# A transformer kernel whose instruction order comes from a planner: two corrections to the planner's costs

## The chip, the cores and the metric

The program runs on the 8 cores of one Trainium2 chip, one launch, with no exchange between the cores. Four cores share a batch element: each of the four computes the whole first block for its batch element (1,024 tokens) and two of the eight 128-token tiles of the second block. The metric is the device time of the slowest core in microseconds (us), the median of several executions.

## The reference

Two blocks on x of shape (2, 1024, 128), all in float32.

```
xn = layernorm(x)
x  = x + attn0(xn) + ffn0(xn)      # attn0: 4 transformer layers; ffn0: xn @ (W + low-rank) + b
xn = layernorm(x)
x  = x + attn1(xn) + ffn1(xn)      # attn1: 16 heads of 64; ffn1: 8 experts, top 2, and a shared one

attn0, per layer:  h = h + softmax(mask(scores * 8**-0.5)) v Wo + bo    # 16 heads of 8
                   h = h + gelu(ln(h) W1 + b1) W2 + b2                 # inner size 512
scores = q k' + rel_shift((q + u) r')                                  # causal
```

## The kernel before

The first block is four layers of causal attention with 16 heads of 8 and an MLP. Tokens are cut into four chunks `c` of 256 queries, heads into four groups `g` of four, so there are 4 x 4 x 4 = 64 attention units (`UNITS`). Stage one is these units with the layer work between them; stage two is the second block.

The work is a list of named steps. A unit consists of these steps:

- `A` (lines 1025 and 1030 on TensorE, 1390 or 1393 on VectorE): scores of a low-precision split of 48 rows, written queries by keys into one of three `bank` buffers of PSUM, from which VectorE takes the row maximum. There are 640 A steps. Of them 576 put one or two plain products in a bank; 64 have two heads with a diagonal block, and then each product (line 1025) is followed by a mask product of the full array (line 1030). The 48 rows lie at partition 0 for even heads and at 64 for odd heads.
- `M` and `M2`: the maxima are transposed (line 1039), negated and split, and two DMAs put them as extra rows beside the queries.
- `B` (lines 1059 and 1063, ScalarE line 871): scores again, keys by queries, 114 rows, for 128 keys and four heads into one of two `scores` buffers, then the exponential. There are 320 B steps.
- `PV` (line 1077): the four heads' products with the values, 9 columns of the array each, at array columns 0, 32, 64 and 96. There are 320 PV steps; they lag B by up to `PBUF` = 4.
- `E`, `T`: the context is copied out by ScalarE (line 878), transposed and divided by its sum.

Between the units of a chunk and those of the same chunk a layer later stand `X`, `O`, `N2`, `L2`, `F1` (line 1105), `F2` (line 1114), `N1`, `L1`, `Q`, `KV`, the split `S1` to `S2R` and the DMAs `SW` and `SR`.

TensorE is used in differently shaped pieces. A steps use 48 of 128 rows, so two of them on different halves of the rows; PV steps use four narrow column pieces; everything else in stage one uses the whole array.

The order of all steps on all engines is written out before the program is built. `make_plan` (line 219) lists the steps with the time of each part on its engine, their dependences and the ring of buffers that they take; `in_order` (line 159) places them one by one. At each turn it takes, of the steps whose predecessors are placed, the one with the smallest key: its earliest start in the model (`first_start`) less a head start per kind (`HEAD_START`), rounded to `TICK` = 0.02 us; ties go by `URGENCY`, where the smaller number goes first (A 1.42, B 1.89, PV 3.32). Every engine then executes its own parts in this one order, and waits on semaphores where data or a buffer is late. Bank buffers are handed out in the order of the list as well. So a planner's time is never a time on the chip; it decides only what stands before what.

The model limits A by the ring of three banks, B by the ring of two score buffers, and lets A run at most `AHEAD` = 6 units ahead of B. Stage two is planned by a second call of `in_order` with its own list, in which `S` (line 1218) and `CV` (line 1242) use half of the rows or of the columns of the array.

Of the kernel before, what the change touches and what calls it, by code (L numbers as in the profile page):

```python
# [20 lines left out]
ACT = mybir.ActivationFunctionType  # L21
# [4 lines left out]
NB, S, D = 2, 1024, 128  # L26
CPB = CORES // NB
NT = S // P
TPC = 2
# [51 lines left out]
def keys_of(u):  # L81

    return (UNITS[u][1] + 1) * TPC
# [7 lines left out]
def a_items(c):  # L91


    out = []
    for x in range(TPC):
        keys = (c * TPC + x + 1) * P
        rest = max(keys - BANK, 0)
        for k0, w in ((0, rest), (rest, keys - rest)):
            n = min(BANK // w, GH // 2) if w else 0
            if n == 2:  # L100
                out += [(x, (y, y + 2), k0, w, k0 == rest) for y in range(2)]
            if n == 1:
                out += [(x, (r,), k0, w, k0 == rest) for r in range(GH)]
    return out
# [51 lines left out]
              "XT": -0.33, "UP": 0.03, "DN": -0.19, "ROUTE": -0.75, "WT": -0.07, "Y": -0.29}  # L156


def in_order(todo, size):

    placed, free, held, order = {}, {}, {ring: [] for ring in size}, []
    after = {}

    def first_start(name):
        _, parts, deps, ring = todo[name]
        t = max([placed[d] + delay for d, delay in deps], default=0.0)
        t = max(t, free.get(parts[0][0], 0.0))
        if ring and parts[0][0] == "PE" and len(held[ring]) >= size[ring]:  # L170
            t = max(t, held[ring][-size[ring]])
        return t

    names = {}
    for name, (_, _, deps, _) in todo.items():
        missing = {d for d, _ in deps}
        names[name] = len(missing)
        for d in missing:
            after.setdefault(d, []).append(name)
    can = [n for n, m in names.items() if not m]  # L180
    def key(name, t):

        t -= HEAD_START.get(name[0], 0.0) + (FIRST if name[1:2] == (0,) and name[0] in FIRST_STEPS else 0.0)
        return round(t / TICK), URGENCY.get(name[0], todo[name][0]), t

    open_m, banked = {}, 0
    while can:

        blocked = open_m and banked - min(open_m.values()) >= NBANK
        name = min((n for n in can if not (blocked and todo[n][3] == "bank")), key=lambda n: key(n, first_start(n)))  # L190
        _, parts, _, ring = todo[name]
        t = first_start(name)
        for i, (engine, time) in enumerate(parts):
            t = max(t, free.get(engine, 0.0))
            if ring and engine == "PE" and len(held[ring]) >= size[ring]:
                t = max(t, held[ring][-size[ring]])
            t = free[engine] = t + time
            t += .2
            if ring and i and parts[i - 1][0] == "PE":
                held[ring].append(t)  # L200
        if ring and parts[-1][0] == "PE":
            held[ring].append(t + 1.0)
        placed[name] = t
        order.append(name)
        if name[0] == "M":
            open_m[name[1]] = banked
        if name[0] == "M2":
            del open_m[name[1]]
        banked += ring == "bank"
        can.remove(name)  # L210
        for n in after.get(name, ()):
            names[n] -= 1
            if not names[n]:
                can.append(n)
    assert len(order) == len(todo)
    return order


def make_plan():
# [3 lines left out]
    def step(name, urgency, parts, deps=(), ring=None):  # L223

        todo[name] = (urgency, parts, [d if isinstance(d[0], tuple) else (d, 0.0) for d in deps], ring)

    def mm(n, passes=4):
        return n * passes / 2400
# [29 lines left out]
    for c in range(NC):  # L258
        u = .01 * c
# [7 lines left out]
    pvs = []  # L267
    for u, (l, c, g) in enumerate(UNITS):
        k = l * NC + c
        items = a_items(c)  # L270
        for i, (x, heads, k0, w, diagonal) in enumerate(items):
            n = len(heads)
            deps = [last_a] if last_a else []
            if i == 0:
                deps += [(("SR", k, LEAD_STEPS - 1), 2.2)]
                if c == 0 and g == 0 and l < 2:
                    deps += [(("POSR", (POS_FIRST, POS_LAST[1])[l]), 2.4)]
            if i == 0 and u >= ABUF:
                deps += [("M", u - ABUF)]
            if i == 0 and u >= AHEAD:  # L280
                deps += [(("B", u - AHEAD, 0), -99.0)]
            last_a = (("A", u, i), -99.0)
            step(("A", u, i), 3, [("PE", mm(n * w, 1 + 0.5 * (n > 1 and diagonal))), ("DVE", n * w / 960 + .07)],
                 deps, "bank")
        step(("M", u), 0, [("DVE", .12), ("PE", .11)], [(("A", u, i), .1) for i in range(len(items))], "bank")
        step(("M2", u), 0, [("DVE", .6), ("DGE", 1.1)], [("M", u)])
        for st in range(keys_of(u)):
            full = st < keys_of(u) - 1
            deps = [(("M2", u), 2.4), (("SR", k, len(READ_STEPS) - 1), 2.2)] + ([(("POSR", POS_LAST[0]), 2.4)] if u == 0 else []) if st == 0 else []
            deps += [(last_b, -99.0)] if last_b else []  # L290
            deps += [pvs[-PBUF]] if len(pvs) >= PBUF else []
            last_b = ("B", u, st)
            step(last_b, 2, [("PE", (.45 if full else .23) + .22 * (st >= keys_of(u) - TPC)),
                             ("ACT", .92 if full else .5)], deps, "scores")
            deps = [last_b] + ([(pvs[-1], -99.0)] if pvs else []) + ([("E", u - 1)] if st == 0 and u else [])
            pvs.append(("PV", u, st))
            step(pvs[-1], 1, [("PE", .49 if full else .28)], deps)
        step(("E", u), 0, [("ACT", .28)], [pvs[-1]] + ([("T", u - 2)] if u >= 2 else []))
        step(("T", u), 1, [("PE", .22), ("DVE", .3)], [("E", u)], "bank")
        if g < NG - 1:  # L300
            continue
        step(("X", k), 0, [("PE", .22), ("ACT", .28)], [("T", u)] + ([("O", k - 2)] if k >= 2 else []), "bank")
        step(("O", k), 0, [("PE", mm(256)), ("DVE", 1.0), ("Pool", .9)], [("X", k), ("NB1", k)], "bank")
        step(("N2", k), 0, [("DVE", .55)], [("O", k)])
        step(("NB2", k), 1, [("Pool", .75)], [("N2", k)])
        step(("L2", k), 0, [("PE", .22), ("ACT", .45)], [("N2", k)] + ([("F1", k - 2)] if k >= 2 else []), "bank")
        step(("F1", k), 0, [("PE", mm(1024)), ("ACT", 4.2)], [("L2", k)] + ([("F2", k - 1)] if k else []), "scores")
        step(("F2", k), 0, [("PE", mm(1024)), ("DVE", 1.0), ("Pool", .9)],
             [("F1", k), ("NB2", k)] + ([("G1", x) for x in range(NC)] if l == LAYERS - 1 else []), "bank")
        if l < LAYERS - 2 and c == NC - 1:  # L310
            step(("W", l + 2), 4, [("DGE", 1.7)], [("F2", k)])
        if l < LAYERS - 1:
            before(k + NC, ("F2", k), 0)
        else:
            step(("NR", k), 0, [("DVE", .55)], [("F2", k)])
            step(("RT", k), 0, [("PE", .22), ("ACT", .28)], [("NR", k)], "bank")
# [21 lines left out]
    for i in range(NP1 // 2):  # L338
        step(("QP", i), 3.5, [("PE", mm(512)), ("ACT", .5)], [("OWT",)], "bank")
    step(("OWR",), 8, [("PE", mm(1024)), ("DVE", .4)], rts + [("OWT",)], "bank")  # L340
    order = in_order(todo, {"bank": NBANK, "scores": 2})


# [22 lines left out]
    for j in range(NHC):  # L366
        deps = [("WT",)] + [("EX", NP1 - 1, 1)] + ([("UP", j - 1)] if j else []) + ([("DN", j - 2)] if j >= 2 else [])
# [4 lines left out]
        if j >= MOE_BUF:  # L372
            step(("ML", j), 0, [("DGE", .5)], [("DN", j - MOE_BUF)])
    return order + in_order(todo, {"bank": NBANK - 1}) + [("OUT",)]


PLAN = make_plan()

BANKED = ("A", "M", "T", "X", "O", "L2", "F2", "L1", "Q", "KV", "G0", "LW", "G1", "RT", "KP", "VP", "QP",
# [1270 lines left out]
```

## Time and profile before

| what | us |
|---|---|
| median of 3 runs | 968.03 |
| lowest, highest | 967.29, 968.68 |
| profiled execution: span of its slowest core | 960.7 |
| spans of the 8 cores | 955.0 to 960.7 |
| TensorE busy in the span | 851.5 (89%) |
| VectorE busy | 633.3 (66%) |
| ScalarE busy | 501.9 (52%) |
| GpSimd busy | 121.9 (13%) |

The profile was taken in an execution of its own, of which the span is shown, from the first to the last instruction of the slowest core; no other time was recorded for that execution. The timed median is 7.3 us longer than this span, for what lies around the instructions. "PE busy" is a union of modelled instruction lengths: a matmul counts as busy until its modelled end, also where the next one waits. The distance from the start of one matmul to the start of the next tells more than the busy share.

Lines of TensorE to know: L1025 and L1030 are A, L1059 and L1063 are B, L1077 is PV. Of VectorE, L1390 is the masked maximum of an A step and L1393 the plain one. `wall` and `xn` rows are layer work.

### The profile page before, as it was taken

The numbers are of one execution on the slowest core, as the hardware profiler recorded it, in microseconds if no ns is written. First come the engines' busy times: TensorE is split into PE (matmuls) and PEld (weight loads), VectorE is DVE, ScalarE is ACT, GpSimd is POOL, SyncE is SP. The second block draws the span as 40 slices with busy tenths as digits, with TensorE's granted clock in tenths as the row PEclk, the third lists the DMA queues.
The fourth block names the chain that finished last, engine by engine and source line by source line (L and its number), as shares of the span: only waits on it lengthen the run. The fifth ranks groups of instructions, "written<-read, shape, count | busy, mean of one in ns | idle before, by whom it ended". The sixth has DMA issues, their size and how long they took to land.

```text
span 960.7 us, 19111 instructions; the slowest of 8 cores (955.0 to 960.7 us)
## 1 busy us (share of the span) xinstructions
PE 851.5 (89%) x7208; PEld 474.4 (49%) x7208; DVE 633.3 (66%) x1912; ACT 501.9 (52%) x727; POOL 121.9 (13%) x168
## 2 busy tenths in 40 slices
PE   2238699999999999999999999999999999888998
PEld 1214254445445545454565444546444476555576
DVE  5324757787777787867678877687788624366532
ACT  1112155666455656655666665456755673465622
POOL 3120101021101230201013111101100001000000
PEclk9555679999998999999999999999999999999999
DMA  9662641211121032201212303140020201000020
GB/s 180 87 135 44 126 116 27 51 33 44 27 51 46 2 100 51 63 14 31 47 46 62 88 2 75 34 132 1 27 51 2 78 2 56 1 2 1 2 77 17
DMA packets 58605, 48.75 MB, mean 51 GB/s; under 512 B 7484, under 2 KB 53714, under 8 KB 58130
## 3 DMA queue, kind: packets, MB, share of 16 engines
q1 hardware_dynamic: 58514, 47.53, 21.4%
q8 instruction: 58, 0.95, 0.4%
q14 instruction: 33, 0.27, 0.1%
HBM read 35.93 MB, written 9.62 MB: 47 GB/s over the span
## 4 chain that ended last, share of the span: by engine, by line
PE 71%; DVE 13%; DMA 6%; ACT 4%; issue 4%; SPq 2%; POOL 0%; DVEq 0%; ACTq 0%
PE bank L1025 14%; PE scores L1059 13%; PE ctxb L1077 12%; DVE bank L1390 4%; PE bank L1114 4%; PE scores L1105 3%; PE scores L1063 3%; DMA p_scr<-parts 2%; PE bank L1030 2%; DMA scr<-parts 2%; PE scores L1218 2%; PE bank L1085 2%; PE bank L1242 2%; SPq L657 2%; PE bank L997 1%
## 5 line engine op out<-in xcount | busy, mean ns | idle before, releaser
L871 ACT ACTIVATE prob<-scores 128x1024 f32<-128x1024 f32 x320 | 295.0, 938 | 245.9 <-PE scores L1059 162.2
L1390 DVE CUSTOM_DVE_ANT_0 bank<-bank,amask 128x512 f32<-128x512 f32 (+1 forms) x384 | 249.0, 691 | 46.8 <-PE bank L1025 43.9
L1025 PE MATMUL bank<-kst,qst 48*128 48x512 bf16 (+3 forms) x768 | 201.1, 341 | 32.4 <-DMA kst<-scr 16.7
L1059 PE MATMUL scores<-qst,kst 114*128 114x256 bf16 (+1 forms) x1280 | 202.8, 267 | 4.7 <-DMA qst<-nm 4.4
L1077 PE MATMUL ctxb<-prob,vst 128*9 128x256 f32 (+1 forms) x2560 | 173.7, 360 | 0.2
L1059 PEld LDWEIGHTS scores<-qst,kst 114*128 114x128 bf16 x1280 | 113.9, 99 | 67.6 <-issue 40.9
L1025 PEld LDWEIGHTS bank<-kst,qst 48*128 48x128 bf16 x768 | 54.8, 93 | 162.0 <-issue 81.1
L1393 DVE TENSOR_REDUCE mxb<-bank 128x2 f32<-128x256 f32 (+2 forms) x192 | 109.1, 596 | 17.2 <-PE bank L1025 16.4
L1063 PE MATMUL scores<-bmask,identb 128*128 128x128 bf16 x512 | 84.7, 223 | 0.0
L1077 PEld LDWEIGHTS ctxb<-prob,vst 128*9 128x9 f32 x2560 | 43.8, 89 | 64.2 <-issue 41.9
L785 POOL TENSOR_SCALAR vare<-mv 128x2 f32<-128x2 f32 x40 | 10.4, 259 | 446.7 <-DVE mv L1303 446.6
L1393 DVE TENSOR_REDUCE mxa<-bank 128x2 f32<-128x256 f32 (+1 forms) x64 | 35.3, 557 | 39.6 <-PE bank L1030 39.2
L1390 DVE DVE_READ_ACCUMULATOR2_ANT mxa<- 128x1 f32 x384 | 54.4, 142 | 0.0
L1063 PEld LDWEIGHTS scores<-bmask,identb 128*128 128x128 bf16 x512 | 51.2, 100 | 0.8 <-issue 0.3
L968 PE MATMUL bank<-ident,xn 128*128 128x128 f32 x72 | 15.7, 303 | 33.6 <-DVE xn L1308 31.7
L1114 PE MATMUL bank<-wall,hid 128*128 128x128 f32 x256 | 38.4, 313 | 2.6 <-DVE mxa L1390 0.8
L1313 DVE TENSOR_TENSOR h<-bank,h 128x256 f32<-128x256 f32 x32 | 13.6, 424 | 39.3 <-PE bank L1114 32.3
L1114 PEld LDWEIGHTS bank<-wall,hid 128*128 128x128 f32 x256 | 35.9, 224 | 6.3 <-issue 4.5
L878 ACT ACTIVATE osb<-ctxb 128x256 f32<-128x256 f32 x64 | 24.5, 383 | 18.6 <-PE ctxb L1077 18.5
L1105 PE MATMUL scores<-x2t,wall 128*128 128x256 f32 x128 | 31.6, 389 | 2.8 <-ACT x2t L820 2.3
L794 POOL TENSOR_TENSOR h<-h,vb 128x256 f32<-128x256 f32 x32 | 23.3, 728 | 81.5 <-DVE xn L1308 75.9
L598 POOL TENSOR_TENSOR w<-w,parts 128x768 f32<-128x768 f32 x14 | 23.0, 1643 | 70.9 <-ACT parts L857 70.9
(195 smaller groups left out, 1061.5 us busy)
## 6 DMA issues: line engine op xcount, KB each, us to landing
scr<-parts SPq DMA_DIRECT2D x16, 576.0 KB, 4.2
qst<-scr SPq DMA_DIRECT2D x32, 192.0 KB
qst<-scr SPq DMA_DIRECT2D x64, 64.0 KB
kst<-scr SPq DMA_DIRECT2D x128, 32.0 KB
wall<-in_moe SPq DMA_DIRECT2D x14, 256.0 KB, 2.7
wall<-in_wall SPq DMA_DIRECT2D x4, 832.0 KB, 5.3
kst<-p_scr SPq DMA_DIRECT2D x16, 128.0 KB
qst<-scr SPq DMA_DIRECT2D x64, 32.0 KB
```

Source lines behind the costliest of these rows:

```text
L598: eng.tensor_tensor(w3[:, buf], w3[:, buf], parts[:, buf, :, 0], ALU.subtract).then_inc(s(f"rest1_{buf}"), 1)
L794: pool.tensor_tensor(h[:, span(k), :], h[:, span(k), :], row, ALU.add).then_inc(s("bias_added"), 1)
L871: act.activation(prob[:, e % PBUF, :, 0:w], scores[n % 2][:, :, 0:w], ACT.Exp, scale=SCALE0).then_inc(s("scores_free"), 1)
L878: act.activation(osb[:, u % 2, :], ctxb[:, 0:CW], ACT.Copy).then_inc(s("context_out"), 1)
L1025: mm = pe.matmul(out, qst[row:row + BLOCK, c, g, r % 2, r // 2, x * P:(x + 1) * P], kst[row:row + BLOCK, l % 2, r % 2, g * GH // 2 + r // ...
L1059: mm = pe.matmul(scores[n % 2][:, r, 0:w], kst[0:KMAX, l % 2, r % 2, g * GH // 2 + r // 2, st * P:(st + 1) * P], qst[0:KMAX, c, g, r % 2, ...
L1063: mm = pe.matmul(scores[n % 2][:, r, 0:P], identb[:, :], bmask[:, :], start=False, stop=True)
L1077: mm = pe.matmul(ctxb[32 * r:32 * r + HD0 + 1, CW - w:CW], vst[:, l % 2, st, g * GH + r, :], prob[:, n % PBUF, r, 0:w], start=(st == 0), s ...
L1105: mm = pe.matmul(scores[n % 2][:, m, :], wall[:, k // NC % 2, W1 + m * P:W1 + (m + 1) * P], x2t[:, k % 2, :], start=True, stop=True)
L1114: mm = pe.matmul(b[:, x * P:(x + 1) * P], hid[:, m, x * P:(x + 1) * P], wall[:, k // NC % 2, W2 + m * P:W2 + (m + 1) * P], start=(m == 0), ...
L1390: ins = dve.tensor_tensor_reduce(b[:, 0:w], b[:, 0:w], amask[:, BANK - w:BANK], 1.0, NEG, ALU.add, ALU.max, out)
L1393: ins = dve.tensor_reduce(out, b[:, 0:n * w].rearrange("p (h t) -> p h t", h=n), AX_X, ALU.max)
```

## The change

The change touches the planner alone. `in_order` remembers which shape of the array the last TensorE step used: `TILED` gives 2 to A, 1 to PV, 2 to S, 3 to CV, and everything else has 0. Where a step's first part is on TensorE and its shape differs from the remembered one, 0.1 us (`RETILE`) is added to its earliest start, and so to its key; the same 0.1 us is added as it is placed. Besides, durations in the first list are altered:

- A on VectorE: 0.603 us for 512 columns becomes 0.853 us for a masked one and 0.688 us for a plain one. A on TensorE: two-headed steps with a mask get 0.25 us a head instead of half a pass.
- B on ScalarE: 0.92 becomes 1.02 us, and 0.5 becomes 0.6 us. B on TensorE changes by 0.01 us.
- PV on TensorE: 0.49 becomes 0.43 us, and 0.28 becomes 0.22 us.
- E on ScalarE: 0.28 becomes 0.38 us.

No instruction is added, removed or altered. What can differ is the order of the steps on each engine, and which bank a step gets.

```diff
--- before.py
+++ after.py
@@ -156,12 +156,16 @@
               "XT": -0.33, "UP": 0.03, "DN": -0.19, "ROUTE": -0.75, "WT": -0.07, "Y": -0.29}
 
 
+TILED = {"A": 2, "PV": 1, "S": 2, "CV": 3}
+RETILE = 0.1
+
+
 def in_order(todo, size):
 
 
 
     placed, free, held, order = {}, {}, {ring: [] for ring in size}, []
-    after = {}
+    after, tiling = {}, [0]
 
     def first_start(name):
         _, parts, deps, ring = todo[name]
@@ -169,6 +173,8 @@
         t = max(t, free.get(parts[0][0], 0.0))
         if ring and parts[0][0] == "PE" and len(held[ring]) >= size[ring]:
             t = max(t, held[ring][-size[ring]])
+        if parts[0][0] == "PE" and TILED.get(name[0], 0) != tiling[0]:
+            t += RETILE
         return t
 
     names = {}
@@ -192,6 +198,10 @@
         t = first_start(name)
         for i, (engine, time) in enumerate(parts):
             t = max(t, free.get(engine, 0.0))
+            if i and engine == "PE" and TILED.get(name[0], 0) != tiling[0]:
+                t += RETILE
+            if engine == "PE":
+                tiling[0] = TILED.get(name[0], 0)
             if ring and engine == "PE" and len(held[ring]) >= size[ring]:
                 t = max(t, held[ring][-size[ring]])
             t = free[engine] = t + time
@@ -280,7 +290,8 @@
             if i == 0 and u >= AHEAD:
                 deps += [(("B", u - AHEAD, 0), -99.0)]
             last_a = (("A", u, i), -99.0)
-            step(("A", u, i), 3, [("PE", mm(n * w, 1 + 0.5 * (n > 1 and diagonal))), ("DVE", n * w / 960 + .07)],
+            step(("A", u, i), 3, [("PE", mm(n * w, 1) + .25 * n * (n > 1 and diagonal)),
+                                    ("DVE", n * w / 960 + (.32 if diagonal and n == 1 else .155))],
                  deps, "bank")
         step(("M", u), 0, [("DVE", .12), ("PE", .11)], [(("A", u, i), .1) for i in range(len(items))], "bank")
         step(("M2", u), 0, [("DVE", .6), ("DGE", 1.1)], [("M", u)])
@@ -290,12 +301,12 @@
             deps += [(last_b, -99.0)] if last_b else []
             deps += [pvs[-PBUF]] if len(pvs) >= PBUF else []
             last_b = ("B", u, st)
-            step(last_b, 2, [("PE", (.45 if full else .23) + .22 * (st >= keys_of(u) - TPC)),
-                             ("ACT", .92 if full else .5)], deps, "scores")
+            step(last_b, 2, [("PE", (.44 if full else .22) + .23 * (st >= keys_of(u) - TPC)),
+                             ("ACT", 1.02 if full else .6)], deps, "scores")
             deps = [last_b] + ([(pvs[-1], -99.0)] if pvs else []) + ([("E", u - 1)] if st == 0 and u else [])
             pvs.append(("PV", u, st))
-            step(pvs[-1], 1, [("PE", .49 if full else .28)], deps)
-        step(("E", u), 0, [("ACT", .28)], [pvs[-1]] + ([("T", u - 2)] if u >= 2 else []))
+            step(pvs[-1], 1, [("PE", .43 if full else .22)], deps)
+        step(("E", u), 0, [("ACT", .38)], [pvs[-1]] + ([("T", u - 2)] if u >= 2 else []))
         step(("T", u), 1, [("PE", .22), ("DVE", .3)], [("E", u)], "bank")
         if g < NG - 1:
             continue
```

## Rows read from the trace of the kernel before

**Rows 1.** The page's busy time of each engine, share of the span, instructions.
```profile
PE 851.5 (89%) x7208; PEld 474.4 (49%) x7208; DVE 633.3 (66%) x1912; ACT 501.9 (52%) x727; POOL 121.9 (13%) x168
```

**Rows 2.** The chain of work that ended last: its shares by engine, then by line.
```profile
PE 71%; DVE 13%; DMA 6%; ACT 4%; issue 4%; SPq 2%; POOL 0%; DVEq 0%; ACTq 0%
PE bank L1025 14%; PE scores L1059 13%; PE ctxb L1077 12%; DVE bank L1390 4%; PE bank L1114 4%; PE scores L1105 3%; PE scores L1063 3%; DMA p_scr<-parts 2%; PE bank L1030 2%; DMA scr<-parts 2%; PE scores L1218 2%; PE bank L1085 2%; PE bank L1242 2%; SPq L657 2%; PE bank L997 1%
```

**Rows 3.** Busy time by stretch: start, end and length, each engine, clock, DMA share, GB/s.
```profile
0.00:150.00 150.00, 83.55 (x500) 45.20 (x504) 75.97 (x237) 37.55 (x53) 27.29 (x46) 0.69 0.57 110
150.00:750.00 600.00, 573.79 (x5244) 298.47 (x5241) 459.88 (x1403) 357.73 (x468) 89.21 (x111) 0.99 0.18 44
750.00:786.00 36.00, 35.57 (x380) 21.36 (x381) 16.03 (x47) 26.46 (x33) 0.93 (x2) 1.00 0.15 53
786.00:961.00 175.00, 158.55 (x1090) 109.38 (x1089) 81.46 (x229) 80.12 (x174) 4.43 (x9) 0.99 0.07 21
```

**Rows 4.** TensorE alone in order of time, 560 to 566: start, length, operation.
```profile
560.32 0.39 PE L1025 MATMUL bank<-kst,qst 48*128 48x512 bf16 x1
560.64 0.28 PE L1059 MATMUL scores<-qst,kst 114*128 114x256 bf16 x1
...
561.16 0.27 PE L1059 MATMUL scores<-qst,kst 114*128 114x256 bf16 x1
561.27 0.22 PE L1063 MATMUL scores<-bmask,identb 128*128 128x128 bf16 x1
561.42 0.60 PE L1025 MATMUL bank<-kst,qst 48*128 48x512 bf16 x3
561.95 1.05 PE L1077 MATMUL ctxb<-prob,vst 128*9 128x256 f32 x16
562.94 0.64 PE L1025 MATMUL bank<-kst,qst 48*128 48x512 bf16 x2
563.51 0.23 PE L1059 MATMUL scores<-qst,kst 114*128 114x128 bf16 x1
...
563.93 0.22 PE L1063 MATMUL scores<-bmask,identb 128*128 128x128 bf16 x1
564.08 0.39 PE L1025 MATMUL bank<-kst,qst 48*128 48x512 bf16 x1
564.40 0.61 PE L1059 MATMUL scores<-qst,kst 114*128 114x256 bf16 x4
564.94 0.39 PE L1025 MATMUL bank<-kst,qst 48*128 48x512 bf16 x1
565.26 0.62 PE L1077 MATMUL ctxb<-prob,vst 128*9 128x256 f32 x8
565.81 0.39 PE L1025 MATMUL bank<-kst,qst 48*128 48x512 bf16 x1
```

**Rows 5.** VectorE alone in order of time, 499 to 501.
```profile
499.61 0.73 DVE L1390 CUSTOM_DVE_ANT_0 bank<-bank,amask 128x512 f32<-128x512 f32 x1
500.26 0.14 DVE L1390 DVE_READ_ACCUMULATOR2_ANT mxa<- 128x1 f32 x1
500.26 0.73 DVE L1390 CUSTOM_DVE_ANT_0 bank<-bank,amask 128x512 f32<-128x512 f32 x1
500.91 0.14 DVE L1390 DVE_READ_ACCUMULATOR2_ANT mxa<- 128x1 f32 x1
```

**Rows 6.** ScalarE alone in order of time, from 504.
```profile
504.88 1.94 ACT L871 ACTIVATE prob<-scores 128x1024 f32<-128x1024 f32 x2 [2.51 <-PE scores L1059]
```

**Rows 7.** Who waited for whom, 150 to 786: total, times, longest.
```profile
PEld bank L1025 <- issue: 75.5, 276, 0.6
PEld bank L1025 <- DVE mxa L1390: 16.2, 41, 1.1
PEld scores L1059 <- ACT prob L871: 10.6, 44, 0.4
```

## The prediction

> **What bounds the kernel now.** I read the page's busy line first [rows 1]: TensorE 89% of the span, VectorE 66%, ScalarE 52%. The chain of waits says the same: 71% of it is TensorE, VectorE has 13%, DMA 6% [rows 2]. Then I cut the span into stretches [rows 3]. From 0 to 150 us the chunks of the first layer come through splits and DMAs one after another: TensorE is busy 83.55 of 150 us at a mean clock of 0.69, and no order of steps can do much about a DMA that is awaited. From 150 to 786 TensorE is busy 609.4 of 636 us (573.79 + 35.57) at a clock of 0.99, VectorE 475.9 (75%), ScalarE 384.2 (60%). From 786 to 961 is the second block. The change plays in the middle stretch.
>
> A busy share of TensorE is no measure of how well it is used, so next comes its own sequence of starts [rows 4]. A matmul of 256 columns in bf16 is followed 0.11 us later by the next one (561.16 to 561.27), so 512 columns are worth about 0.215 us. But an A step of 512 columns is followed by B or PV only after 0.32 us (560.32 to 560.64, 564.08 to 564.40, 564.94 to 565.26). A mask of 128 columns should take 0.06 us and is followed by A after 0.15 (561.27 to 561.42, 563.93 to 564.08). Two PV steps take 0.99 us (561.95 to 562.94) and a single one 0.55 (565.26 to 565.81), so a further PV costs 0.44, and 0.11 of the 0.55 belongs to leaving PV. Each time the shape of the array changes, some 0.09 to 0.11 us pass in which no new matmul starts; each time it stays, nothing is lost. I take 0.095, which is the middle of the most frequent kinds of pairs over the whole trace. Ten changes stand between 560.32 and 565.81: 0.95 of 5.49 us.
>
> The Trainium skill has the same thing in "TensorEngine Tiling (Array Packing)", section "Tiling Modes": a change of the tiling mode drains TensorE. The trace agrees, with 0.09 to 0.11 us a change.
>
> Over all TensorE rows up to 786 us, from the first A step at 64.3 us on, I count 1,209 changes of shape, 1,090 of them after 150 us: 104 us of 636. The starts with columns at full rate and 0.095 for each change fill 571 of the 636 us; 64 us is true waiting. So TensorE is 90% full in this stretch, and one sixth of that is draining. 75.5 us of the weight loader's idle time ahead of A steps that ended with nothing the trace can name, 276 times 0.27 us [rows 7], is mostly this drain and the stream in front of it.
>
> **The change, part by part.**
>
> 1. *The 0.1 us in the key.* Of the 1,209 changes, 192 lie within the 64 two-headed A steps with masks, three in each, and no order removes them. The list that the kernel before writes has 1,002 between its steps (the 15 left over come from masked two-headed steps, which end in the full array's shape): 411 runs of A for 640 A steps, 261 runs of PV for 320, 331 runs of the rest. In that list every kind competes at an equal start, A wins ties, then B, and PV comes last, which gives the A, PV, A, B pattern of [rows 4]. With 0.1 us on the key, five ticks, a step of the present shape goes first whenever it could start as early as another. After a B the other score buffer is mostly free: a B and a PV and two A need 2 x 0.215 + 0.44 + 0.44 = 1.31 us of TensorE and three or four changes, while ScalarE needs 0.92 us for the exponential [rows 6]. So pairs B B and PV PV come into reach; PV may lag by four, so it can wait for its pair. Against this stands the ring of three banks: an A step occupies VectorE for 0.65 us (499.61 to 500.26 to 500.91 [rows 5]) and TensorE for 0.215, so A steps can go in a row only after VectorE has caught up. Runs of A would go from a mean of 1.56 to perhaps 1.7 (376 runs), PV from 1.23 to 1.7 (188), the rest from 331 to about 290. That is 854 changes, 148 fewer. These run lengths are my judgement, the softest number here. 148 x 0.095 = 14.1 us, all on the engine that sets the end. Bounds: 0.095 x 350 = 33 us, if all three kinds go in pairs (320 A + 160 PV + 170 others = 650); and -6 us, see the third rival.
>
> 2. *A steps side by side.* In [rows 4] three A steps take 561.42 to 561.95, 0.53 us: less the change 0.43, which is two lengths of 0.215, not three. Even and odd heads use different halves of the rows and two of the three ran together. Over the trace 261 pairs of A matmuls follow each other directly; 64 lie within a plain two-headed step on the same rows, and of the other 197, 112 (0.57) start under 10 ns apart. 35 more adjacent A steps would give 35 x 0.57 x 0.2 = 4.0 us. Bounds: 0, if the third bank is always late, and 91 x 0.57 x 0.2 = 10.4 us with 320 runs.
>
> 3. *Times of VectorE and ScalarE.* The planner now holds a masked A for 0.853 us on VectorE and the exponential for 1.02 us. As the time from start to finish these are right: 0.65 + 0.14 = 0.79 and more [rows 5], and 1.94 us for two exponentials is 0.92 for the first and 1.02 for the last [rows 6]. As the time until the engine takes the next one they are too long, by 0.2 and 0.1 us. The gain: it no longer places A on a bank that is still being read. Such waits of A's weight load for the masked maximum are 16.2 us [rows 7]. They are partly a lack of banks, and I take a quarter of them, 4 us. The cost: 384 x 0.2 = 77 us of VectorE time that isn't there, which brings VectorE in the plan (470 us for A, about 147 for the rest up to the end of stage one) near TensorE (551 us of work and some 85 of changes), so that the plan believes in two bounds where the chip has one. Bounds: +16 us, all such waits gone, to -14 us (third rival).
>
> 4. *PV at 0.43 for 0.49, E at 0.38.* 0.44 in the trace, so nearer the truth; sixteenths of a step in the key. Nothing, with 2 us to either side.
>
> 5. *What other engines take back.* The same VectorE and ScalarE work would stand in a stretch that is about 20 us shorter: VectorE goes from 75% to 77%. And groups make the work of the other two engines come in bursts. Three A in a row hand VectorE 3 x 0.65 = 1.95 us at once, two B hand ScalarE 1.94 us. I take back 5 us; between 0 and 19 us (waiting up from 10% to 13% of 636).
>
> 6. *Stage two.* 50 changes of shape in 175 us, 4.8 us, and the plan's other durations are as before. Nothing, with 3 us to either side. The start, to 150 us, hangs on DMAs; nothing, with 3 us to either side, as one late split there shifts all that follows.
>
> Sum: 14.1 + 4.0 + 4 - 5 = 17 us less. The profiled span of 960.7 us would become 943.7, and with the 7.3 us by which the timed median of 968.03 exceeds that span, 951 us.
>
> **The rivals.**
>
> *Grouping works far better.* B and PV in pairs nearly everywhere, 650 changes between steps: 33 us, 10 for A side by side, less about 12 taken back: 31 us, so 937. For it: ScalarE is only 60% busy and the two score buffers allow it. Against it: a greedy choice at each turn sees only what can start now, and an exponential that isn't finished can't be grouped.
>
> *The gain turns into waits.* The changes fall by 150 but VectorE and ScalarE get bursts, and TensorE waits 13 to 16 us more for a bank or a finished exponential: 968, no difference. For it: B's loads already wait 10.6 us for exponentials [rows 7]. Against it: 64 us of waiting in 636 leave air, and pieces of up to four PV are buffered. The Trainium skill warns of it in "TensorEngine Tiling (Array Packing)", section "PSUM Bottleneck": faster matmuls don't speed up emptying PSUM. In [rows 5] it is 0.65 us for emptying against 0.215 for filling.
>
> *The too long VectorE time pulls the A steps apart.* If the plan sees VectorE as its bound, a bank comes free every 0.85 us, A stands alone, with one B or one PV (0.44 + 0.1) and little more between two. With 500 runs of A for 411, PV and the rest staying at 230 and 330, there are 1,060 changes: 58 x 0.095 = 5.5 us more. 89 neighbouring pairs of A are lost, 89 x 0.57 x 0.2 = 10 us. A late A also means late maxima, so B of the next unit waits; another 3 us, against 4 us of bank waits saved. Slower by 14 us: 982. It decides from about 440 runs of A on, when PV and the rest don't group. For it: 617 us of VectorE in the plan against 636 of TensorE. Against it: where VectorE is short, time on TensorE is free in the plan, and B or PV group then.
>
> **How the numbers follow.** The forecast (944 to 962) gets 0.54, strong grouping (932 to 944) 0.14, gain turned into waits (around 968) 0.10, A pulled apart (972 to 990) 0.22. The runs of the kernel before lie within 0.07% of their median, and I take 0.2% (2 us) as the least that counts as a difference. Faster: 0.54 + 0.14 + 0.01 = 0.69. Same: 0.08. Slower: 0.22 + 0.01 = 0.23. For 8 times in 10 I leave out the lowest 0.06 and the highest 0.13: 934 to 978. The likeliest case alone is 944 to 962.
>
> **What would show it.** In the profile after, the same TensorE window as in [rows 4] should show x16 rows of L1077 and L1059 x8 more often, with fewer starts of new shapes: under 1,080 changes in all (about 1,060). The idle time of A's weight loads that no wait explains should fall from 75.5 us towards 65. The busy line should keep VectorE and ScalarE in microseconds and raise their share. The end of stage one should come at about 770 for 786, and stage two should last 175 us as before. The forecast is wrong if changes of shape stay above 1,150, if A after A becomes rarer than 261, or if waits of TensorE for L1390, L1393 or L871 rise by more than 10 us.

## The result and the profile after

The changed kernel takes 1,067.7 us, the kernel before 968.2 us in the same session: 99.5 us more. The ratio on record is 1.104 (95% interval 1.102 to 1.106). The forecast was 951 us, the range 934 to 978. It was wrong in sign and far outside the range. Some executions fall into a slower state of the chip, whatever the kernel, and every time and ratio below is taken from the other executions alone.

The page of the changed kernel, its slowest core: span and busy times, then the span in 40 slices (busy tenths, and the granted clock of TensorE in tenths), then the chain that ended last, by engine and by line. Line numbers are 11 higher than before, so L1036 is the product of A, L1041 its mask, L1070 and L1074 are B, L1088 is PV, L1401 and L1404 are A's maxima on VectorE, L1050 is M.

```profile
span 1065.2 us, 19118 instructions; the slowest of 8 cores (1055.9 to 1065.2 us)
PE 906.7 (85%) x7208; PEld 498.2 (47%) x7208; DVE 631.7 (59%) x1912; ACT 502.9 (47%) x731; POOL 121.1 (11%) x168
...
PE   1258488998999999889999897999898889978998
PEld 1224254612555552155565413465554435745576
DVE  4427356697256679833667796246668772356632
ACT  1103245501677670056767501577764646355642
...
PEclk8657678955999996589999955999999989999999
...
PE 57%; DVE 23%; DMA 6%; ACT 5%; issue 5%; SPq 2%; POOL 1%; DVEq 0%; ACTq 0%
```

The work is the same: VectorE 631.7 us and ScalarE 502.9 us answer to 633.3 and 501.9 [rows 1]. But VectorE and ScalarE now take turns. In slices 9 and 10, 16 and 17, 24 and 25 VectorE stands at 9 and then 6 to 8, ScalarE at 0 or 1, and there TensorE's clock is 5 or 6; in between ScalarE is at 5 to 7, and VectorE, which starts at 2 or 3 right after the first two of them, only comes up to 7. The chain has moved from TensorE (71% [rows 2]) to VectorE (13% before, 23% now).

By stretch of the changed kernel, columns as in [rows 3]:

```profile
0.00:150.00 150.00, 73.37 (x446) 42.93 (x447) 68.28 (x211) 34.11 (x49) 26.48 (x46) 0.70 0.58 110
150.00:894.00 744.00, 678.54 (x5701) 349.05 (x5699) 484.32 (x1483) 387.82 (x512) 92.06 (x117) 0.87 0.14 38
894.00:1065.00 171.00, 154.82 (x1070) 106.20 (x1062) 79.14 (x218) 81.00 (x170) 2.58 (x5) 0.99 0.08 22
```

Stage one ends at 894 instead of 786; stage two takes 171 us instead of 175. All of the loss is in the middle stretch, 744 us instead of 636, at a mean clock of 0.87 instead of 0.99.

Three times in it there are nearly only A steps. The same core, the first and second of these stretches, with the stretch between them and the third:

```profile
204.00:252.00 48.00, 43.92 (x168) 12.47 (x166) 45.33 (x118) 5.30 (x7) 3.29 (x2) 0.62 0.15 37
252.00:400.00 148.00, 137.10 (x1321) 80.35 (x1321) 83.47 (x276) 96.38 (x128) 23.55 (x30) 0.93 0.15 40
400.00:450.00 50.00, 43.33 (x124) 10.63 (x123) 47.67 (x136) 1.54 (x3) 1.65 (x3) 0.57 0.06 14
600.00:654.00 54.00, 46.67 (x157) 12.08 (x155) 50.81 (x144) 5.38 (x9) 1.65 (x3) 0.61 0.09 20
```

In 48 us TensorE starts 168 matmuls where the stretch after it has 1,321 in 148 us. Its busy time of 43.92 us hides this, because each matmul is booked with its modelled length. VectorE is full (45.33 of 48), ScalarE has 7 instructions. In order of time, TensorE, VectorE and ScalarE of the same core:

```profile
214.97 8.34 PE L1036 MATMUL bank<-kst,qst 48*128 48x512 bf16 x14 [0.37 <-DVE mxb L1404]
223.46 8.56 PE L1036 MATMUL bank<-kst,qst 48*128 48x384 bf16 x15 [0.15 <-DVE mxa L1401]
...
255.18 0.80 PE L1050 MATMUL bank<-ident,mxa 128*8 128x128 f32 x3 [0.86 <-DVE mxa L1410]
...
226.38 0.73 DVE L1401 CUSTOM_DVE_ANT_0 bank<-bank,amask 128x512 f32<-128x512 f32 x1
227.03 0.14 DVE L1401 DVE_READ_ACCUMULATOR2_ANT mxa<- 128x1 f32 x1
227.03 0.73 DVE L1401 CUSTOM_DVE_ANT_0 bank<-bank,amask 128x512 f32<-128x512 f32 x1
...
259.77 1.02 ACT L882 ACTIVATE prob<-scores 128x1024 f32<-128x1024 f32 x1 [49.10 <-PE scores L1070]
```

14 A products take 8.34 us, 0.6 each, which is VectorE's pace (0.65 for a masked one of 512 columns, less for plain and narrower ones), not TensorE's 0.215. M, which several finished units had been waiting for, comes only at 255.18, and ScalarE gets its first exponential after 49.10 us of nothing. The written order says the same: between two M steps stand runs of 68, 68 and 67 A steps. A waits for a bank that is freed two A steps ahead of the end of VectorE's queue; M begins on VectorE, so its earliest start is the end of that queue, less a head start of 0.28. Once the model believes VectorE to be the bound, A has the smaller key each time, until `AHEAD` forbids the next one. (This is read from the code; x3 below tests it.) Without M there is no B, and without B nothing else for TensorE.

Who waited for whom in the changed kernel, 150 to 894:

```profile
ACT prob L882 <- PE scores L1070: 174.1, 85, 49.1
PEld bank L1036 <- DVE mxa L1401: 70.9, 138, 0.8
PEld bank L1036 <- DVE mxb L1404: 47.7, 116, 1.0
ACT prob L882 <- PE scores L1074: 47.5, 52, 2.4
PEld bank L1036 <- issue: 33.5, 119, 0.8
PEld scores L1070 <- ACT prob L882: 9.7, 29, 0.7
```

And three rows of the kernel before, 150 to 786, which [rows 7] leaves out:

```profile
ACT prob L871 <- PE scores L1059: 138.1, 116, 6.6
ACT prob L871 <- PE scores L1063: 73.7, 78, 3.2
PEld bank L1025 <- DVE mxb L1393: 6.4, 21, 0.5
```

A's weight loads waited 16.2 us for the masked maximum in [rows 7] and wait 70.9 now; for the plain one they waited 6.4 and wait 47.7. The idle time ahead of them that ended with nothing the trace names fell from 75.5 to 33.5 us: the changes of shape did become fewer.

From the starts of all TensorE rows, with columns at full rate, up to 0.095 us for each change of shape and the rest as waiting, the stretch from 150 us to the last PV divides so:

| us | before | after | difference |
|---|---|---|---|
| columns at the full clock | 468.3 | 477.9 | +9.6 |
| more for columns at the lower clock | 5.9 | 66.8 | +60.9 |
| changes of shape (1,088 and 688) | 102.7 | 64.4 | -38.3 |
| waiting | 58.5 | 134.7 | +76.2 |
| sum | 635.4 | 743.8 | +108.4 |

So the change did what it says, 400 changes of shape fewer. The 38 us for them are this count times the price taken from the trace before; the trace after bears the price out at full clock. In these rows A products of 512 columns, two side by side, are followed by PV or B after 0.32 us, as in [rows 4], and the groups of B and PV are longer:

```profile
308.04 0.39 PE L1036 MATMUL bank<-kst,qst 48*128 48x512 bf16 x2
308.36 1.05 PE L1088 MATMUL ctxb<-prob,vst 128*9 128x256 f32 x16
309.35 0.39 PE L1036 MATMUL bank<-kst,qst 48*128 48x512 bf16 x2
309.67 0.72 PE L1070 MATMUL scores<-qst,kst 114*128 114x256 bf16 x5
```

The other three lines of the table grew by 147 us. The second line is not all loss of its own: in the A-only stretches VectorE sets the pace and a slower matmul is hidden. Of the 66.8 us, 41.2 are columns of A, 25.6 of everything else. So the lines are a book-keeping of the trace, and not four causes that were each tried alone.

### The profile page after: what moved, and what is told of

It reads as the page before. It is cut to its first block, busy times and chain, and to the rows that moved or that the text cites. A ratio compares the mean times of both kernels' runs of the same rounds, so it can differ in the third digit from the quotient of the medians.

```text
span 1065.2 us, 19118 instructions; the slowest of 8 cores (1055.9 to 1065.2 us)
## 1 busy us (share of the span) xinstructions
PE 906.7 (85%) x7208; PEld 498.2 (47%) x7208; DVE 631.7 (59%) x1912; ACT 502.9 (47%) x731; POOL 121.1 (11%) x168
## 4 chain that ended last, share of the span: by engine, by line
PE 57%; DVE 23%; DMA 6%; ACT 5%; issue 5%; SPq 2%; POOL 1%; DVEq 0%; ACTq 0%
PE scores L1070 11%; PE ctxb L1088 10%; DVE bank L1401 9%; PE bank L1036 8%; DVE mxb L1404 6%; PE scores L1116 3%; PE bank L1125 3%; SPq L668 2%; PE bank L1041 2%; DMA p_scr<-parts 2%; PE scores L1074 2%; ACT prob L882 2%; DMA scr<-parts 2%; PE scores L1229 2%; DMA qst<-nm 2%
## 5 line engine op out<-in xcount | busy, mean ns | idle before, releaser
L882 ACT ACTIVATE prob<-scores 128x1024 f32<-128x1024 f32 x320 | 289.4, 937 | 254.3 <-PE scores L1070 195.7
L1401 DVE CUSTOM_DVE_ANT_0 bank<-bank,amask 128x512 f32<-128x512 f32 (+1 forms) x384 | 247.7, 693 | 56.7 <-PE bank L1036 54.8
L1036 PE MATMUL bank<-kst,qst 48*128 48x512 bf16 (+3 forms) x768 | 239.5, 394 | 44.4 <-DMA kst<-scr 17.4
L1070 PE MATMUL scores<-qst,kst 114*128 114x256 bf16 (+1 forms) x1280 | 208.1, 278 | 18.5 <-DMA qst<-nm 13.6
L1088 PE MATMUL ctxb<-prob,vst 128*9 128x256 f32 (+1 forms) x2560 | 159.7, 367 | 0.7 <-ACT prob L882 0.4
L1070 PEld LDWEIGHTS scores<-qst,kst 114*128 114x128 bf16 x1280 | 123.9, 102 | 70.2 <-issue 28.8
L1036 PEld LDWEIGHTS bank<-kst,qst 48*128 48x128 bf16 x768 | 57.8, 96 | 202.5 <-DVE mxa L1401 72.2
L1404 DVE TENSOR_REDUCE mxb<-bank 128x2 f32<-128x256 f32 (+2 forms) x192 | 105.9, 594 | 23.5 <-PE bank L1036 23.3
L1088 PEld LDWEIGHTS ctxb<-prob,vst 128*9 128x9 f32 x2560 | 53.3, 90 | 73.8 <-issue 29.3
L1074 PE MATMUL scores<-bmask,identb 128*128 128x128 bf16 x512 | 85.4, 224 | 0.0
L1404 DVE TENSOR_REDUCE mxa<-bank 128x2 f32<-128x256 f32 (+1 forms) x64 | 35.7, 558 | 73.3 <-PE bank L1041 72.8
L831 ACT ACTIVATE xt<-bank,vc 128x256 f32<-128x256 f32 x16 | 9.0, 565 | 105.2 <-PE bank L979 101.9
L1401 DVE DVE_READ_ACCUMULATOR2_ANT mxa<- 128x1 f32 x384 | 54.2, 141 | 0.0
L1074 PEld LDWEIGHTS scores<-bmask,identb 128*128 128x128 bf16 x512 | 51.6, 101 | 1.4
L1125 PE MATMUL bank<-wall,hid 128*128 128x128 f32 x256 | 35.7, 298 | 2.3 <-DVE mxa L1401 1.8
```

What stands on the lines that cost most here:

```text
L882: act.activation(prob[:, e % PBUF, :, 0:w], scores[n % 2][:, :, 0:w], ACT.Exp, scale=SCALE0).then_inc(s("scores_free"), 1)
L1036: mm = pe.matmul(out, qst[row:row + BLOCK, c, g, r % 2, r // 2, x * P:(x + 1) * P], kst[row:row + BLOCK, l % 2, r % 2, g * GH // 2 + r // ...
L1070: mm = pe.matmul(scores[n % 2][:, r, 0:w], kst[0:KMAX, l % 2, r % 2, g * GH // 2 + r // 2, st * P:(st + 1) * P], qst[0:KMAX, c, g, r % 2, ...
L1074: mm = pe.matmul(scores[n % 2][:, r, 0:P], identb[:, :], bmask[:, :], start=False, stop=True)
L1088: mm = pe.matmul(ctxb[32 * r:32 * r + HD0 + 1, CW - w:CW], vst[:, l % 2, st, g * GH + r, :], prob[:, n % PBUF, r, 0:w], start=(st == 0), s ...
L1125: mm = pe.matmul(b[:, x * P:(x + 1) * P], hid[:, m, x * P:(x + 1) * P], wall[:, k // NC % 2, W2 + m * P:W2 + (m + 1) * P], start=(m == 0), ...
```

## The experiments

All are planner changes; no instruction differs. "Changes" and "runs" are counted in the written order up to the last PV. Every order but that of x4 has a run of 16 A steps near its start, the kernel before too; the expectations leave it out when they speak of the longest runs.

**Each half alone.** The first has `RETILE = 0.1` and all durations of the kernel before, the second `RETILE = 0.0` and all new durations.

```
x1_gap_only:        ("DVE", n * w / 960 + .07)   ("ACT", .92 if full else .5)   ("PE", .49 if full else .28) ...
x2_durations_only:  RETILE = 0.0
```

> Only the 0.1 us for a change of the array's shape; all durations as in the kernel before. The written order has 561 changes of shape in stage one (1,002 before, 561 with the whole change) and one run of 65 A steps and one of 11, where the whole change has three of 67 to 68. Theory 1, long runs of A are the loss: each A in a run over 10 costs 0.4 us (VectorE takes 0.62, TensorE would need 0.215), each change of shape saved gives 0.095 us: 968 + 76 x 0.4 - 441 x 0.095 = 956 us. Theory 2, grouping of B and PV itself starves the other engines, with the 60 us of the measured loss that theory 1 leaves open: about 1,016 us.

Measured: 1,026.0 us, ratio 1.060 (1.055 to 1.066).

> Only the new durations, with 0 us for a change of shape. The written order has 875 changes of shape and runs of 70, 58, 39, 23 and 18 A steps. Theory 1 (long runs are the loss): 968 + 208 x 0.4 - 127 x 0.095 = 1,039 us. Theory 2 (grouping is the loss): little grouping is left, 60 x 127/441 = 17 us on top of the direct cost of the runs if both hold, 1,056 us, and about 985 if only grouping counts. Theory 3, that truer durations do no harm: 968 us.

Measured: 1,064.2 us, ratio 1.100 (1.096 to 1.105). Theory 3 falls: the durations alone, with 127 changes fewer and no preference for a shape, cost nearly all that the whole change costs. By the ratios the gap alone costs 58 us and the durations alone 97, and the two don't add up (the whole change costs 99.5). Theory 1 alone misses x1 by 70 us and x2 by 25. Theory 2, whose size was fitted to the whole change, misses x1 by 10 and x2 by 79; both together miss x2 by 8.

**VectorE's rate in place of its latency.** In the whole change:

```diff
-("DVE", n * w / 960 + (.32 if diagonal and n == 1 else .155))
+("DVE", n * w / 960 + (.12 if diagonal and n == 1 else .07))
```

> The whole change, but VectorE's part of an A step is planned with the distance from one start to the next that the trace shows (0.65 us masked, 0.60 plain for 512 columns) in place of the time from start to finish (0.853 and 0.688). 580 changes of shape, runs of 18, 17 and 14 A steps at most. Theory 1: 968 + 49 x 0.4 - 422 x 0.095 = 948 us. Theory 2: some 57 us more, 1,005 us.

Measured: 1,005.5 us, ratio 1.039 (1.036 to 1.043). 62 of the 99.5 us come back. The longest run of A is 18. The overlong VectorE times are the largest single cause that was isolated, as a masked A is planned at 0.853 us where VectorE takes the next one after 0.65. Theory 2 had said 1,005 us here, theory 1 948.

**M ahead of waiting A steps.** In the whole change:

```diff
-"M": 0.28
+"M": 1.0
```

> The whole change, but the step M has a head start of 1.0 us in the key in place of 0.28, so that it is no longer outbid by A steps that wait for a bank. 627 changes of shape, no run of A over 10. Theory 1: 968 - 375 x 0.095 = 932 us. Theory 2: some 51 us more, 983 us.

Measured: 1,049.3 us, ratio 1.085 (1.081 to 1.090). No run over 10, and still only 18 of the 99.5 us back. Theory 1 expected 932, theory 2 expected 983; both fall, theory 2 in spite of its hit at x3. The long runs are the most visible part of the loss and not its core. Waits for whom in this kernel, 150 to 894, and the middle stretch of this kernel and of the one before it in this list:

```profile
ACT prob L882 <- PE scores L1070: 167.2, 94, 9.7
ACT prob L882 <- PE scores L1074: 72.6, 48, 11.0
```

```profile
150.00:876.00 726.00, 642.86 (x5666) 348.36 (x5658) 491.39 (x1480) 384.52 (x508) 92.03 (x117) 0.89 0.15 39
```

```profile
150.00:831.00 681.00, 620.33 (x5550) 350.75 (x5550) 477.96 (x1448) 378.76 (x501) 89.45 (x115) 0.91 0.16 42
```

ScalarE no longer waits 49.1 us at once, but up to 9.7 and 11.0 us, and 240 us in all for scores, where it waited 222 with the whole change and 212 in the kernel before: many middle-sized turns in place of three large ones. The clock stays at 0.89 and 0.91.

**How much preference for a shape.** These four have the durations of the kernel before and charge 0.1 us when a step is placed; they differ in what the key gets besides. What the key gets is part of the earliest start, though, so it is charged as well: for a step that begins on TensorE a change costs the planner 0.11 us in y2, 0.13 in y3, and in y4 0.2 for every step but A. Only y1 charges 0.1 us for all.

```
y1_charge_only:  first_start: t += 0.0     y2_key_001:  t += 0.01     y3_key_003:  t += 0.03
y4_a_free:       first_start: t += 0.1, but only if name[0] != "A"
```

> The durations of the kernel before; the 0.1 us for a change of shape is charged when a step is placed and no longer counts in the key, so no step is preferred for its shape. 936 changes of shape in the written order of stage one (1,002 before), no run of A steps over 10. Theory G, grouping costs more than it saves, sized by the run with VectorE's rate (422 changes fewer, 37 us slower, 0.088 us net a change): 968 + 66 x 0.088 = 974 us. Theory D, a change costs 0.095 us and nothing else matters: 962 us. Theory P, the time follows the planner's own end of stage one (731.6 here, 740 at 1,005 us, 865 at 1,067 us, so 0.5 us a us): 1,001 us.

Measured: 999.9 us, ratio 1.033 (1.030 to 1.035).

> As the run that charges 0.1 us at placing alone, but 0.01 us for a change of shape counts in the key: little more than a tie-break. 820 changes, no run of A over 10. Theory G: 968 + 182 x 0.088 = 984 us. Theory D: 951 us. Theory P (planner's end 725.0): 997 us.

Measured: 989.4 us, ratio 1.022 (1.020 to 1.024).

> The same with 0.03 us in the key: 610 changes, 270 runs of A, none over 10, so it groups as much as the whole change without its three long runs. Theory G: 968 + 392 x 0.088 = 1,002 us. Theory D: 931 us. Theory P (736.2): 1,003 us.

Measured: 1,004.2 us, ratio 1.037 (1.031 to 1.043).

> The durations of the kernel before, 0.1 us charged at placing for every change and counted in the key for every step but A. So B and PV may wait to be grouped and A goes whenever a bank is free: 843 changes, 324 runs of A (410 before). Theory G: 968 + 159 x 0.088 = 982 us. If only the grouping of A costs (its waits for a bank are what grew), less: 159 x 0.095 saved and 86 of 169 lost runs' share of 30 us, about 968 us. Theory D: 953 us. Theory P (772): 1,021 us.

Measured: 1,023.8 us, ratio 1.058 (1.055 to 1.061).

Theory D fails all four times, by 38 to 73 us. Theory G meets y3 (1,002) and misses y2 by 5 us, but fails where it counts: y1 has the fewest changes removed and should be the least slow of the four; it is 10.5 us slower than y2, which groups more. And y4, with 843 changes, is slower than y3 with 610; G had 982 for it, and the variant in which grouping of A alone costs had 968. Neither the number of changes nor the size of groups orders these times. Theory P does: 1,001, 997, 1,003 and 1,021 expected, 999.9, 989.4, 1,004.2 and 1,023.8 measured. It is a line through two earlier runs and no more. Its planner's ends for y2 to y4 hold the double charge; with 0.1 us charged once, y4's end is 753 and not 772, and the line gives 1,012. Laid on x1 (end 744.7) it gives 1,007 for 1,026.0, and on the old order with the old costs and 0.1 us a change (719) it gives 995 for 968. The middle stretches of y1 and of y2:

```profile
150.00:825.00 675.00, 635.09 (x5648) 330.32 (x5646) 466.95 (x1456) 388.04 (x508) 89.49 (x115) 0.97 0.16 42
```

```profile
150.00:817.00 667.00, 622.35 (x5639) 335.36 (x5635) 474.11 (x1467) 386.40 (x507) 91.22 (x116) 0.96 0.17 43
```

y1 differs from the kernel before by nothing but an honest 0.1 us when a step is placed. It has about as many changes (1,023 in the trace against 1,088), and a clock of 0.97, and is 3.3% slower. Divided as in the table above, its stretch has about 25 us more of waiting, 12 more for the lower clock, 9 more of columns (only 74 pairs of A products start together, 112 before) and 6 less for changes.

**All orders on one scale.** To compare them I placed each written order, unchanged, step by step with the changed planner's costs and 0.1 us for each change. This is arithmetic of the planner, not a time on the chip. Beside it stands the last PV in each trace, and the time after 150 us in which TensorE was granted the lower clock.

| kernel | order placed with the changed costs | stage one ends in the trace | difference | us at the lower clock |
|---|---|---|---|---|
| before | 780.9 | 785.6 | +5 | 14 |
| y2 | 821.4 | 817.4 | -4 | 51 |
| y1 | 837.0 | 825.2 | -12 | 46 |
| y3 | 810.7 | 832.1 | +21 | 106 |
| x3 | 800.3 | 830.7 | +30 | 120 |
| x1 | 833.2 | 852.8 | +20 | 130 |
| y4 | 863.7 | 853.9 | -10 | 51 |
| x4 | 826.6 | 875.8 | +49 | 164 |
| x2 | 866.5 | 891.0 | +25 | 184 |
| after | 865.5 | 893.9 | +28 | 196 |

Two things stand in this table. First, the changed costs describe the kernel before well (780.9 for 785.6), and by these same costs the old order ends 85 us ahead of the one that the changed planner picks. The costs knew; the greedy choice, with its head starts and urgencies, did not find the order that it already had. This is not one unlucky list: with every head start shifted at random by up to 0.02 us, one tick, the middle of 100 such orders ends at 792 for the planner before, 798 for x3, 827 for x4, 840 for y1 and 863 for the changed one. The old list's own 780.9 lies in the better part of its neighbours (773 to 815). But single orders of the changed planner then end anywhere from 792 to 894, so a few us between two of these kernels say nothing of the constant in which they differ. Second, what the arithmetic leaves open goes with the clock: up to 51 us at the lower clock the difference is -12 to +5 us, from 106 us on it is +20 to +49. That orders in bursts pay for the clock besides fits this, but the two only go together here; no run changed the clock alone.

## Why the prediction was wrong, point by point

- *What bounds the kernel, and 0.095 us a change.* Right for the kernel before, and the price holds after; but the order that came out is no longer bound by TensorE alone (its share of the chain fell from 71% to 57%).
- *Number of changes (part 1).* 854 between steps were expected, 561 came (193 runs of A, 155 of PV, 214 of the rest, for 376, 188 and 290); in the trace 792 up to the last PV (1,209 before) and not about 1,060. This was the rival of far better grouping (650), to which 0.14 was given, and which on its own terms promised 937 us.
- *A steps side by side (part 2).* Missed. Directly following A products rose from 261 to 461, but pairs that start within 10 ns fell from 112 to 103: the next A had no bank. The forecast was 4 us less, with 0 as its worst; the columns at full clock grew by 9.6.
- *Times of VectorE (part 3).* The plan with two bounds was foreseen and its effect was read the wrong way. I expected 4 us of bank waits saved, or at worst A steps pulled apart. Instead A's weight loads wait 70.9 us for the masked maximum in place of 16.2, since a plan that is bound by VectorE places A next to A and nothing between. x3 shows the size: this one duration is worth 62 us. The sum also holds 77 us of VectorE time that isn't there for the masked steps alone; the 256 plain steps, planned at 0.688 where 0.60 passes, add to it.
- *PV and E (part 4).* Put at nothing; no run takes them alone.
- *What other engines take back (part 5).* This is the step that failed by most. It allowed 5 us, at most 19. The waiting grew by 76.2 us, and the cost of columns at the lower clock, for which the sum had no term at all, by 60.9. Stage one was to end at about 770 us and ended at 893.9.
- *Under all of it:* the sum took the order of before and removed changes from it. The whole choice was made anew, and the new order was worse as a whole. y1 shows this with the 0.1 us charged and nothing else: no shape preferred, no duration altered, 31 us slower. That `HEAD_START` and `URGENCY`, fitted to other costs, are the reason is argued and not shown (see below).
- *Slower rival (0.22).* The sign was among the cases, and its premise, a plan that takes VectorE for its bound, came true. What it drew from it, A standing alone with more changes, did not happen; 14 us was its price, 99.5 the loss.
- *Stage two (part 6).* Nothing, with 3 us to either side: 4 us less.
- Of the signs named for a miss one came true: waits for L1390 and L1393 (L1401 and L1404 now) rose by far more than 10 us. The other two, over 1,150 changes and A after A rarer than 261, did not; those for the exponentials stayed (9.7 us for B's loads, 10.6 before).

The Trainium skill's sentence in "TensorEngine Tiling (Array Packing)", section "PSUM Bottleneck", which I used for the rival of no gain, agrees with the A-only stretches: 0.6 us a step is VectorE emptying the bank, and TensorE waits for it with products of 0.215 us.

## What stays open

That badly fitted constants are the reason for the worse choice is argued from the table and from y1, and not shown by its opposite: head starts and urgencies fitted anew to the changed costs. By the planner's arithmetic such constants exist (varied at random under the changed costs, they give orders that end at about 765 where the old one ends at 780.9), but none of them ran on the chip. Also open is how much of the lower clock's 61 us is a cost of its own; an experiment that keeps TensorE busy in the waits for a bank wasn't tried. y4 was meant to free A alone from the preference, but charges B and PV twice, so what that freedom does by itself is open too. No variant that ran beats the kernel before; the best, y2, is 2.2% slower.

## What to carry to other kernels

Before a new cost goes into a greedy planner, place the old order with the new costs and compare it with the order that the planner now picks: here that says 781 against 866 without any run. Give a pipelined engine two numbers, how long until it takes the next instruction (0.65 us) and how long until the result is there (0.79 us in [rows 5], with the read-out), as the first is what it can do and the second what others wait for. x3 shows what the first is worth; no run gave the planner both. A saving on the busiest engine is worth its price only while the other engines keep working in the same stretch: read busy times in windows of 50 us, side by side.

## What the runs showed of the hardware that I had not expected

TensorE's clock fell to its lower level (1.2 of 2.4 GHz) in stretches in which its busy share still read 87 to 92%: 43.92 of 48 us with a mean granted clock of 0.62, and 43.33 of 50 us with 0.57. What it did there was one product of 512 columns or fewer every 0.6 us. Orders with no run of A over 18 (x3, x4 and y3) also spent 106 to 164 us of the stretch at the lower level, where the kernel before spent 14; full-array work then ran at that level too (32 us more for it in x3, 5 us before).
